# A new order of the per-tile work on TensorE, VectorE and ScalarE in a fused adapter and feed-forward kernel

### What does this kernel compute?

```python
h = gelu(einsum('bct,bch->bht', x * cmask, W_sess[sess]) + b_sess[sess])      # hidden
c = (einsum('bht,hs->bst', h, W2) + b2) * (t < len)                           # cond
x = x + (c.astype(f16) @ dequantized_W + bias)                                # ffn, x1
y = x @ base_weight.T + base_bias + (x @ A_lora[id].T) @ B_lora[id].T         # h
H = y @ W.T + b                                                               # main
z = y @ A                                                                     # z
d = z[anchors] @ LiMEs.T
logits = 0.5 * H[anchors, :8] / max|H[anchors, :8]| + 0.5 * d / max|d|
p = softmax(logits); w = p * sigmoid((p - second_best(p)) / 0.5); w /= sum(w) + 1e-9
out = x + H + (z * (repeat(w, 2) @ LiMEs)) @ Bmat * 0.5
```

### What does the change do?

On TensorE the slot's order becomes: five main products, the transpose of h, the last z product, two main products, h and z, cond, the feed-forward with the x1 transposes, the transposes of c, hidden. Before it was: feed-forward with x1 transposes, four main products (in odd slots main stands first), transpose of h, last z product, cond, h and z, three main products, transposes of c, hidden. On ScalarE the copies of hT and z go ahead of those of f and x1. On VectorE add_main, hT, the z sums and the mask go ahead of c, and f_bias, cT, x_lo and x1 follow. The constant rows of Bstk are made in four steps in slots 7 to 10 in place of one chain at the end of slot 6. The entry to the loop is put in the same order.

```diff
--- before.py
+++ after.py
@@ -194,7 +194,7 @@
             "zT_columns", "zT_copied", "z_columns", "G_z_hi", "G_z_ready", "L_z_ready"))
         s_bbS, s_cz2p, s_cz2, s_czp, s_cz, s_crowp, s_crow = (sem(n) for n in (
             "bbS_ready", "cz_rows", "cz_rows_copied", "cz_psum", "cz_ready", "crow_psum", "crow_ready"))
-        s_Bm_split, s_bst = sem("Bm_split"), sem("Bmat_split")
+        s_Bm_split, s_crow_step, s_bst = sem("Bm_split"), sem("crow_step"), sem("Bmat_split")
         s_wg = [sem(f"wsel_in{u}") for u in range(NW)]
         s_lzd = [sem("lz_in0"), sem("lz_in1")]
         s_Lr = [sem(f"L_rows_in{u}") for u in range(NW)]
@@ -561,21 +561,21 @@
             f_copy(3)
             x_hi(2)
             gelu(5)
+            hT_hi(0)
+            z_lo(1)
             f_copy(4)
             x_hi(3)
-            hT_hi(0)
-            z_lo(1)
             hT_hi(1)
             z_lo(2)
             gelu(6)
             for n in range(S_MAIN, NT + 4):
+                hT_hi(n - 4)
+                if n - 3 < NT:
+                    z_lo(n - 3)
                 if n - 1 < NT:
                     f_copy(n - 1)
                 if n - 2 < NT:
                     x_hi(n - 2)
-                hT_hi(n - 4)
-                if n - 3 < NT:
-                    z_lo(n - 3)
                 if n + 1 < NT:
                     gelu(n + 1)
 
@@ -702,13 +702,20 @@
                 dve.wait_ge(s_rowsel, 1)
                 stt(crow[last32, :], crow[last32, :], rowsum[last32, 2:3], ps_7[last32, :], ALU.mult, ALU.add).then_inc(s_crow, 1)
 
-            def constant_rows_of_Bstk():
-                dve.wait_ge(s_crow, 1)
-                link(nc.vector.tensor_copy(f32r_row[last32, :], crow[last32, :]))
-                link(lo_of(crow[last32, :], crow[last32, :], f32r_row[last32, :]))
-                link(ts_(crow[last32, :], crow[last32, :], rowsum[last32, 1:2], None, ALU.mult))
-                stt(Bstk[last32, :], f32r_row[last32, :].bitcast(F32), rowsum[last32, 0:1], crow[last32, :],
-                    ALU.mult, ALU.add).then_inc(s_bst, 1)
+            def constant_rows_of_Bstk(step):
+
+                if step == 0:
+                    dve.wait_ge(s_crow, 1)
+                    nc.vector.tensor_copy(f32r_row[last32, :], crow[last32, :]).then_inc(s_crow_step, 1)
+                    return
+                dve.wait_ge(s_crow_step, step)
+                if step == 1:
+                    lo_of(crow[last32, :], crow[last32, :], f32r_row[last32, :]).then_inc(s_crow_step, 1)
+                elif step == 2:
+                    ts_(crow[last32, :], crow[last32, :], rowsum[last32, 1:2], None, ALU.mult).then_inc(s_crow_step, 1)
+                else:
+                    stt(Bstk[last32, :], f32r_row[last32, :].bitcast(F32), rowsum[last32, 0:1], crow[last32, :],
+                        ALU.mult, ALU.add).then_inc(s_bst, 1)
 
             def sum_hz(t):
                 dve.wait_ge(s_zlo, t + 1)
@@ -852,27 +859,23 @@
             make_x1(3)
             cT_copy(4)
             x_lo(2)
-            f_bias(4)
-            make_x1(4)
             hT_lo(0)
             sum_hz(1)
             mask_h(1)
-            x_lo(3)
             make_c(5)
+            constant_row()
+            f_bias(4)
             hT_lo(1)
             add_z(0)
             sum_hz(2)
             mask_h(2)
+            x_lo(3)
             cT_copy(5)
-            constant_row()
+            make_x1(4)
             time_mask(6)
             for n in range(S_MAIN, NT + 5):
-                if n - 1 < NT:
-                    f_bias(n - 1)
-                if n < NT:
-                    make_c(n)
-                if n - 2 < NT:
-                    x_lo(n - 2)
+                if n > S_MAIN and (n - S_MAIN) % 2 == 1 and (n - S_MAIN) // 2 < NI:
+                    add_main((n - S_MAIN) // 2)
                 if n - 4 < NT:
                     hT_lo(n - 4)
                 add_z(n - 5)
@@ -880,15 +883,19 @@
                     sum_hz(n - 3)
                     mask_h(n - 3)
                 if n < NT:
+                    make_c(n)
+                if 7 <= n < 11:
+                    constant_rows_of_Bstk(n - 7)
+                if n - 1 < NT:
+                    f_bias(n - 1)
+                if n < NT:
                     cT_copy(n)
+                if n - 2 < NT:
+                    x_lo(n - 2)
                 if n - 1 < NT:
                     make_x1(n - 1)
-                if n > S_MAIN and (n - S_MAIN) % 2 == 1 and (n - S_MAIN) // 2 < NI:
-                    add_main((n - S_MAIN) // 2)
                 if n + 1 < NT:
                     time_mask(n + 1)
-                if n == 6:
-                    constant_rows_of_Bstk()
 
             dve.wait_ge(s_zc, NT)
             link(tt(zall[:, :, 0:2 * NE], zall[:, :, 0:2 * NE], cz[:, 0:2 * NE].unsqueeze(1).to_broadcast([P, NT, 2 * NE]), ALU.add))
@@ -1248,10 +1255,10 @@
             c_transposes(4)
             hidden(5)
             constant_row()
-            ffn_and_x1(4, 3)
             h_transpose(0)
             h_and_z(1)
             cond(5)
+            ffn_and_x1(4, 3)
             h_transpose(1)
             h_to_z(0)
             h_and_z(2)
@@ -1259,18 +1266,15 @@
             hidden(6)
             for n in range(S_MAIN, NT):
                 t, at = (n - S_MAIN) // 2, 7 * ((n - S_MAIN) % 2)
-                if at > 0:
-                    main(t, at, 4)
-                ffn_and_x1(n - 1, n - 2)
-                if at == 0:
-                    if t > 0:
-                        pe.wait_ge(s_evac, t)
-                    main(t, 0, 4)
+                if at == 0 and t > 0:
+                    pe.wait_ge(s_evac, t)
+                main(t, at, 5)
                 h_transpose(n - 4)
                 h_to_z(n - 5)
+                main(t, at + 5, 2)
+                h_and_z(n - 3)
                 cond(n)
-                h_and_z(n - 3)
-                main(t, at + 4, 3)
+                ffn_and_x1(n - 1, n - 2)
                 c_transposes(n)
                 if n + 1 < NT:
                     hidden(n + 1)
```

### What did one profiled run look like?

How to read it: one execution, slowest core, us unless ns; L and a number is a source line. 1 busy time by engine, 2 the same in 40 slices (tenths; PEclk the granted TensorE clock), 3 DMA queues, 4 the chain that set the end, 5 groups by cost and what they waited for, 6 DMA issues and landing times.

```text
span 191.5 us, 4014 instructions
## 1 busy us (share of the span) xinstructions
PE 170.5 (89%) x1328; PEld 119.9 (63%) x1328; DVE 127.4 (67%) x309; ACT 73.7 (39%) x166; POOL 69.1 (36%) x97
## 2 busy tenths in 40 slices
PE   2879969998989969979979979989999999899993
PEld 1757633665656747556656755656778868588881
DVE  3689996585684595995477467556764499554951
ACT  0477661545653616543542653463332301022000
POOL 6266983003313507663542733103132832310000
PEclk9999996999999999999999999999999999999999
DMA  4997900497473632766251253414213355524993
GB/s 138 306 278 181 310 27 14 157 266 269 162 245 96 232 105 79 234 200 214 67 165 48 65 168 81 126 55 137 74 55 123 120 162 166 133 98 139 378 345 125
DMA packets 25260, 30.36 MB, mean 159 GB/s; under 512 B 7416, under 2 KB 16504, under 8 KB 25240
## 3 DMA queue, kind: packets, MB, share of 16 engines
q1 hardware_dynamic: 21440, 20.05, 33.0%
q0 software_dynamic: 3328, 9.96, 17.3%
q10 hardware_dynamic: 472, 0.09, 0.2%
HBM read 19.34 MB, written 6.55 MB: 135 GB/s over the span
## 4 chain that ended last, share of the span: by engine, by line
PE 53%; DVE 33%; issue 5%; DMA 4%; ACT 4%; SPq 1%; DVEq 0%; ACTq 0%
PE ps_all L1201 15%; PE ps_all L1150 6%; DVE xT_all L601 5%; DVE c L608 5%; PE ps_all L1052 5%; PE ps_all L1117 4%; DMA x_all<-in_L_cond_base_weight 4%; DVE x_all L601 3%; PE ps_all L1106 3%; PE ps_all L1154 3%; PE ps_all L1033 3%; DVE W L601 2%; DVE f L601 2%; PE ps_all L1345 2%; DVE zall L601 2%
## 5 line engine op out<-in xcount | busy, mean ns | idle before, releaser
L1201 PE MATMUL ps_all<-G,xT_all 128*128 128x512 f32 x192 | 52.5, 404 | 0.0
L1201 PEld LDWEIGHTS ps_all<-G,xT_all 128*128 128x128 f32 x192 | 34.2, 189 | 8.6 <-issue 2.6
L341 POOL DMA_INDIRECT wsel<-in_L_cond_W_sess,idx_w x16 | 16.2, 1014 | 52.1 <-PE ps_all L1106 46.7
L489 ACT ACTIVATE gel<-ps_all,bsess 128x256 f32<-128x256 f32 x64 | 25.1, 475 | 22.1 <-PE ps_all L1106 22.1
L353 POOL DMA_INDIRECT lz<-L_z_dram,idx_l x16 | 15.9, 994 | 28.8 <-PE ps_all L1188 27.2
L601 DVE TENSOR_TENSOR xT_all<-ps_all,xT_all 128x512 fp32r<-128x512 f32 (+2 forms) x37 | 18.8, 509 | 10.0 <-ACT xT_all L423 9.4
L1150 PE MATMUL ps_all<-W,cT 128*128 128x512 f16 x64 | 21.1, 380 | 2.3 <-DVE x_all L601 2.3
L362 POOL DMA_INDIRECT WT<-L_dram,idx_l x16 | 15.3, 957 | 16.2 <-PE ps_all L1205 12.9
L423 ACT ACTIVATE xT_all<-ps_all 128x512 fp32r<-128x512 f32 (+1 forms) x36 | 15.5, 456 | 14.6 <-PE ps_all L1188 6.3
L601 DVE TENSOR_TENSOR f<-f,bias 128x512 f16<-128x512 f16 x16 | 6.8, 424 | 20.8 <-ACT f L423 20.8
L601 DVE TENSOR_TENSOR x_all<-x_all,ps_all 128x512 f32<-128x512 f32 x23 | 14.7, 681 | 8.5 <-PE ps_all L1345 8.3
(11 more groups left out here) (181 smaller groups left out, 275.4 us busy)
## 6 DMA issues: line engine op xcount, KB each, us to landing
out<-x_all SPq DMA_DIRECT2D x16, 256.0 KB, 2.7
x_all<-in_x SPq DMA_DIRECT2D x3, 1024.0 KB, 5.4
az<-AT SPq DMA_DIRECT2D x44, 64.0 KB
L_dram<-xT_all SPq DMA_DIRECT2D x4, 512.0 KB, 3.7
Wbs<-AT SPq DMA_DIRECT2D x20, 64.0 KB
x_all<-in_L_ffn_W SPq DMA_DIRECT2D x2, 512.0 KB, 4.2
x_all<-in_L_cond_base_weight SPq DMA_DIRECT2D x2, 512.0 KB, 7.6
x_all<-in_L_cond_lora_B_w SPq DMA_DIRECT2D x4, 256.0 KB, 7.5
```

The source lines that it names most:

```text
L341: nc.gpsimd.indirect_dma_start(wsel[:, u, :], None, W_sess.rearrange("s c h -> (s c) h"), bass.IndirectOffsetOnAxis(idx_w[:, t:t + 1], 0)) ...
L489: nc.scalar.activation(gel[:, j, :], ps[j][:, 0:TH], ACT.Gelu, bias=bsess[:, BT * t + j:BT * t + j + 1]).then_inc(s_gelu, 1)
L1201: mm(dst, xT_all[:, t, a * KC + j, :], G[:, c, j, :], start=i == 0, stop=False, skip_group_check=True)
```

### What were the times without the change?

| | before |
|---|---|
| time, median of 3 runs | 191.45 us |
| profiled execution, its own time | 193.21 us |
| span of the profiled execution | 191.5 us |
| mean granted TensorE clock | 0.991 |
| TensorE busy | 170.5 us (89%) |
| VectorE busy | 127.4 us (67%) |
| ScalarE busy | 73.7 us (39%) |
| GpSimd busy | 69.1 us (36%) |
| main products (192 matmuls of 128x512) | 52.5 us |
| GELU | 25.1 us |

### What was expected?

TensorE was taken to set the pace in the steady slots, busy 12.03 of 13.4 us. Terms -5.6 - 1.1 + 0.7 = -6.0 us, plus about 0.4 us less wait of the first hidden, gave 185.1 us, range 183.2 to 188.5.

### Did it help?

The kernel now needs 3.1% less time.

With the change the kernel takes 185.98 us (median of 4 runs, 185.84 to 186.60) against 191.69 us before (median of 4 runs, 191.12 to 193.1): ratio 0.969, interval 0.9643 to 0.9736. That is 5.7 us less, and it lies in the forecast range. Against later medians of the kernel before (191.36 and 191.22 us) the gain is 5.4 and 5.2 us.

The account below looks back on a forecast made before the run.

Parts of the forecast that it names:

- The slots: TensorE's steady slots, 75 to 140 us: 5.6 of the 6.0 us of waits for zsum, x_all and wsel go.
- The cover for x1: TensorE between hidden and the feed-forward: 2 to 3 us of main products, z and cond cover x1.
- The entry: Before the loop: the 1.11 us wait of the transpose for hm goes, and the first hidden waits about 0.4 us less.
- the wait of the h transpose: Before the loop on TensorE: this 1.11 us wait goes, as the feed-forward now stands in between.
- the first hidden: At the entry to the loop on TensorE: its wait shrinks by about 0.4 us.
- The exit: After the loop: f and x1 of the last tile follow z work, so the 0.59 us wait grows about 0.7 us.
- The strongest way to the other side: Ten slots: late z_lo on ScalarE makes c_transposes wait about 1.0 us each, giving 195.5 us; slower given 0.05.
- The steps of the constant rows: VectorE in the slots: four steps of 0.4 to 0.7 us each fit in gaps where it waits for f.

### Why was the prediction right?

**The main cause.** In the steady slots TensorE waited for VectorE and GpSimd, 6.0 us between 75 and 140 us, for want of its own work between what it handed over and what it needed back. For 3.3 us of this hidden waited for zsum: only three main products and the transposes of c stood between z and hidden, the copy of z and the start of hidden were 1.32 us apart, and VectorE was at x_lo and the low half of hT when the copy ended. For 2.3 us the feed-forward waited for x1, in the even slots, where it came right after hidden. In the new order cond and the feed-forward cover zsum, main products, z and cond cover x1, and neither wait is left in the slots: the ten slots went from 66.04 to 60.06 us. That the place of z decides is shown by moving cond (0.59 us) back ahead of h and z on TensorE, with all else of the change in place: the slots took 66.11 us and the kernel 190.92 us, against 185.98 us with z first and 191.36 us before, now with c as what came late. No run separates the worth of the new place of z from that of the new place of the feed-forward, and none put z into a PSUM bank that hidden doesn't write.

**The slots: right.** The prediction was that 5.6 of 6.0 us of waits would go. All of them went, 0.5 us of other ones appeared in the first two slots, and the slots became 5.98 us shorter. The cover for x1 was put too low, at 2 to 3 us of work; 3.7 us stand between hidden and the feed-forward.

**The entry: right in its main term.** It was put at 1.1 us for the wait of the h transpose and 0.4 us for the first hidden, 1.5 us together. The first went; the second didn't (0.69 us of wait after, 0.63 us before), as h and z of tile 2 still stand right ahead of the transposes of c and that hidden. So this term, for which no reason was given, was wrong. The entry became 1.33 us shorter, and with the old entry put back on all three engines the kernel took 187.16 us in place of 185.98 us.

**The exit: the mis-sized term.** The prediction said that behind the slots the one wait of 0.59 us grows by about 0.7 us. It grew by 0.45 us, but there came a second one of 0.87 us ahead of the last feed-forward, and the exit became 1.35 us longer. The step left out is that x1 of tile 14 is now the last big work of VectorE's last slot, too, while TensorE has only seven main products there to cover it, where each slot has hidden, seven main products, z and cond. With the h transpose, the last z product and h and z of that step put ahead of the feed-forward the first wait went, the exit took 6.84 us in place of 8.14 us, and the kernel 184.08 us in place of 185.98 us. That the total still came within 0.9 us of the forecast owes something to the slots' gaining 0.4 us more than was counted.

**The strongest way to the other side: right in its place, not in its time.** It was that c, behind zsum and the mask, would be late at its transposes by 1.0 us in each slot, for 195.5 us. In the changed kernel c is ready 0.20 to 0.22 us before its transposes in nine of the ten slots, and 0.06 us before them in the first. With z only 0.59 us later it was late in each slot, and nearly the whole gain was lost, so this was where the change could fail. ScalarE was not what made it late: the copy of z comes right when h and z end (85.15 and 85.18 us).

**The steps of the constant rows: not settled.** The prediction put them in VectorE's gaps at no cost, and in the slots that hold them TensorE doesn't wait for VectorE. What the splitting is worth against one chain isn't settled: with the four steps put back into one chain at the end of slot 6 the kernel took 187.36 us, but with an interval that overlaps that of the changed kernel, and a trace in which a DMA wait of 1.57 us covers most of the chain.

**Half a change.** Both halves that were run are far slower than the kernel before. With the slots of TensorE alone in the new order the kernel took 240.51 us, with those of VectorE and ScalarE alone 222.73 us (one run each). The Trainium skill, "PSUM — Partial Sum Buffer", section "Engine vs sequencer instructions", says that the queues of ScalarE and VectorE are strictly first in, first out, and that matmuls start and complete in program order. The traces agree: with TensorE's order alone changed, z was ready at 107.21 us and was copied at 110.25 us, behind f and x1 in ScalarE's program.

### What carries over to other kernels?

When the busiest engine waits a little in each slot, look for the round trip through the other engines that ends last, and put the independent work of that engine between its start and its return; here 0.59 us of work on the wrong side of z was worth 5 us. Change the order on all engines together, since both half-changed orders here were slower than either whole one, and check which operation becomes last in the slot: its consumer in the first step behind the loop has less to hide behind. Compare stretches between the same instructions, not whole spans, as the setup alone moved by up to 2.2 us between executions, 1.7 us of it a dip of the clock.

### What did the runs show of the hardware?

**A wait costs TensorE more than the idle time that the profile puts down to it.** In the changed kernel with cond put ahead of h and z on TensorE, where c comes late, the transposes of c start 0.64 us after the last transpose of x1 starts (93.37 to 94.01 us), in the changed kernel 0.11 us after it (86.87 to 86.98 us): 0.53 us lost, of which the row calls 0.37 us idle. The other 0.16 us is overlap: the last transpose of x1 takes 0.27 us in both, and without the wait the next ones start 0.11 us after its start, while it is still under way (by its end as the profile models it; the starts are recorded). Over the ten slots 3.7 us of recorded waits go with 6.05 us of longer slots; the 0.53 us make 5.3 us of it, and the rest isn't traced to one place. The Trainium skill, "TensorE: Matmul & The Clock Gate", section "Step-by-step: what each phase is for", says that a weight load is pulled ahead of matmuls still in flight. The traces agree: the weight load of these transposes begins at 86.88 us in the changed kernel, 0.10 us ahead of its matmul, and at 94.01 us, together with it, where c was late.

**After longer waits the granted clock was lower.** Stretches of the run with VectorE's and ScalarE's slots alone in the new order (length; busy us and instructions of TensorE, its weight loads, VectorE, ScalarE and GpSimd; then the clock, the DMA share and GB/s):

```profile
99.00:105.40 6.40, 3.87 (x39) 2.68 (x37) 2.37 (x7) 1.53 (x4) 2.14 (x3) 1.00 0.50 130
105.40:108.10 2.70, 1.36 (x21) 0.52 (x21) 2.67 (x6) 1.28 (x4) 0.51 (x1) 0.60 0.18 51
108.10:112.50 4.40, 4.40 (x14) 2.90 (x14) 0.01 (x1) 0.28 (x1) 2.04 (x3) 0.50 0.07 22
```

TensorE was busy 3.87 of 6.40 us, then 1.36 of 2.70 us, and the clock granted fell to 0.50, its lower level of 1.2 GHz, while it then worked without a pause. In the run with TensorE's order alone the five main products at 102.49 us took 2.11 us, against 1.43 us in the changed kernel; TensorE stayed busy from there on, and the clock was 0.57 from 102.5 to 105.9 us and 0.92 from 105.9 to 109.0 us. Over these two runs the mean clock was 0.938 and 0.893; in the changed kernel it is 0.999. The Trainium skill, "TensorE: Matmul & The Clock Gate", section "What's actually happening", says that an idle TensorE is held at 1.2 GHz and that activity releases it to 2.4 GHz; the traces agree. This is part of why both half-changed orders came out 23 to 30 us slower than expected; how large a part wasn't isolated.

**A dip of the clock in the setup comes in some executions and not in others.** In the profiled execution of the kernel before, TensorE was busy 0.69 us of the 2 us from 26 us on, and the granted clock then was 0.80, 0.50 and 0.85 in the next three stretches of 2 us; in the changed kernel it was busy 0.38 us there, and the clock stayed at 1.00. Between the same two instructions of TensorE, hidden of tile 1 and of tile 2, the first took 14.43 us and the second 12.76 us. The run with TensorE's slots alone in the new order had the dip too, and took 14.22 us there. Of the 24 later executions of the kernel before, 16 had a mean clock of 1.000 and took 190.93 to 191.72 us, and 8 had one of 0.991 and took 192.81 to 194.16 us. What decides between the two isn't shown.
